# Attention group 0 moved into the last projection tiles and beside the expert routing

### What is the reference?

```python
xn = layernorm(x)
# attention: 32 query heads of 16, 8 key/value heads, causal
q, k, v = rope(xn @ wq), rope(xn @ wk), xn @ wv
s = softmax(q @ k.T / sqrt(16) + mask) @ v @ wo
# experts: the best two of eight for every row
top2 = top_k(xn @ W_gate + b_gate, 2)
g = silu(mean(relu(xn @ W_e[e] + b_e[e]) for e in top2))
x = x + s * g
# second layer: a convolution along the sequence (state space) times silu of a linear layer
x = x + conv(layernorm(x)) * silu(layernorm(x) @ w.T + bias)
```

### What was edited?

Group 0's loads, first pass, second pass and values leave stage B. Its queries and keys are loaded into a buffer of their own (`qt_first`) as soon as the first batch is stored; its ten scores and maxima are dealt over the last four projection tiles (`AHEAD`), all in one bank; the last batch's transposes use one bank instead of two. Its exponentials, selections and values stand among the routing's instructions, and group 1's first pass takes the place that group 0's had there. Sixteen of the 32 place columns are made on ScalarE (Abs, then Relu of 1 - x). In the diff below the sequences of VectorE, ScalarE and TensorE, and the SP queue, come in this order, with the functions for the places ahead of SP. The parts of the expert bias are made in the first batch, the loads of the last experts move to SP, and the stores of the last batch's parts and the output weights' loads go ahead of group 1's maxima in the SP queue. The expert tiles start with group 1.

```diff
-SIZES = [(0, 0, 0, 2, 2)] + [SIX, SIX, EIGHT] * 9 + [SIX, EIGHT, (2, 2, 1, 1, 0), (0,) * GAPS]
+SIZES = [NONE, (0, 0, 0, 2, 2)] + [SIX, EIGHT] * 12 + [SIX, SIX] + [SIX, EIGHT, (2, 2, 1, 1, 0), NONE]
...
+        AHEAD = ((0, 1, 2), (3, 4, 5), (6, 7, 8), (9,))
...
             def sequence(b, more):
...
+                    first = () if more else AHEAD[u]
+                    for n in first[:1]:
+                        maxima(e, 0, 0, n)
+                    if first == AHEAD[-1]:
+                        maxima_parts(e, st, 0, 0)
+                        maxima_rows(e, 0, 0)
                     ahead(b, u, more, 1, low)
                     ahead(b, u, more, 3, moments)
-                    rope(b, u)
+                    rope(b, u, first[1:2])
+                    for n in first[2:]:
+                        maxima(e, 0, 0, n)
...
-            for n in range(3):
-                maxima(e, 0, 0, n)
+            for n in (0, 1):
+                maxima(e, 0, 1, n)
             turned_low(NB - 1, 1)
             dve_slots(e, st)
+            turned_low(NB - 1, 2)
             dve_tiles(e, st)
-            turned_low(NB - 1, 2)
             dve_places(e)
-            for n in range(3, 6):
-                maxima(e, 0, 0, n)
+            for n in (2, 3):
+                maxima(e, 0, 1, n)
+            turned_low(NB - 1, 3)
             dve_tokens(e, st)
-            maxima(e, 0, 0, 6)
+            for n in (4, 5):
+                maxima(e, 0, 1, n)
             dve_rows(e, st)
-            turned_low(NB - 1, 3)
-            for n in range(7, NJ):
-                maxima(e, 0, 0, n)
-            maxima_parts(e, st, 0, 0)
+            for n in range(6, NJ):
+                maxima(e, 0, 1, n)
+            maxima_parts(e, st, 0, 1)
+            maxima_rows(e, 0, 1)
             dve_experts(e, st)
-            maxima_rows(e, 0, 0)
             for n in (0, 1):
-                maxima(e, 0, 1, n)
+                maxima(e, 0, 2, n)
...
             value_columns(NB - 1, TPB - 1)
...
+            for n in (0, 1):
+                exps(e, 0, 0, n)
+            turned_high(NB - 1, 2)
+            for n in range(2, 6):
+                exps(e, 0, 0, n)
+            act_places(e)
+            turned_high(NB - 1, 3)
+            for n in range(6, NJ):
+                exps(e, 0, 0, n)
+            maximum_rows(e, 0, 1, 1)
...
             def sequence(b, more):
                 for u in range(TPB):
+                    if not more:
+                        e.wait_ge(a_xl[u % 2], nth(b, u))
...
+                    first = () if more else AHEAD[u]
+                    for n in first[:1]:
+                        scores_1(e, 0, 0, n)
...
+                        for n in first[1:2] if signal is a_q else first[2:]:
+                            scores_1(e, 0, 0, n)
+                        if first == AHEAD[-1] and signal is a_q:
+                            turn_maxima(e, 0, 0)
...
-            scores(e, (0, 1), (0, 0), (), None)
+            scores(e, (0,), (0, 1), (), None)
...
-            scores(e, (2,), (0, 0), (), None)
+            scores(e, (1,), (0, 1), (), None)
             pe_route(e)
+            scores(e, (), None, (0, 1), (0, 0))
             turn_qk(NB - 1, 2)
-            scores(e, (3, 4, 5), (0, 0), (), None)
+            scores(e, (), None, (2, 3, 4, 5), (0, 0))
+            scores(e, (2,), (0, 1), (), None)
             turn_qk(NB - 1, 3)
+            scores(e, (3, 4), (0, 1), (6, 7), (0, 0))
             pe_back(e)
-            scores(e, (6, 7, 8), (0, 0), (), None)
+            scores(e, (5,), (0, 1), (8, 9), (0, 0))
             pe_tokens(e)
-            scores(e, (9,), (0, 0), (), None)
-            turn_maxima(e, 0, 0)
-            scores(e, (0, 1), (0, 1), (), None)
+            scores(e, (6,), (0, 1), (), None)
+            values(e, 0, 0, ORDER[0])
+            scores(e, (7,), (0, 1), (), None)
+            for j in ORDER[1:3]:
+                values(e, 0, 0, j)
+            scores(e, (8, 9), (0, 1), (), None)
+            values(e, 0, 0, ORDER[3])
+            turn_maxima(e, 0, 1)
+            scores(e, (0, 1), (0, 2), (), None)
...
-            shape = [P, TOPK * NT, P]
-            nc.vector.tensor_tensor(of_place, slot_p.rearrange("p k n -> p (k n)").unsqueeze(2).to_broadcast(shape),
-                                    iota_b[:, :].unsqueeze(1).to_broadcast(shape), ALU.is_equal).then_inc(r_place, 1)
+            shape = [P, ON_DVE, P]
+            nc.vector.tensor_tensor(of_place[:, 0:ON_DVE], slot_p.rearrange("p k n -> p (k n)")[:, 0:ON_DVE].unsqueeze(2).to_broadcast(shape),
+                                    const("iota").unsqueeze(1).to_broadcast(shape), ALU.is_equal).then_inc(r_place, 1)
+
+        def act_places(e):
+
+            a, place_of = nc.scalar, slot_p.rearrange("p k n -> p (k n)")
+            e.wait_ge(r_slots, 1)
+            for n in range(ON_DVE, TOPK * NT):
+                i = a.activation(of_place[:, n], const("iota"), ACT.Abs, bias=place_of[:, n:n + 1], scale=-1.0)
+            i.then_inc(r_place_diff, 1)
+            e.wait_ge(r_place_diff, 1)
+            a.activation(of_place[:, ON_DVE:], of_place[:, ON_DVE:], ACT.Relu, bias=1.0, scale=-1.0).then_inc(r_place_high, 1)
...
             for s in range(2):
                 maximum_rows(e, 0, 0, s)
+            for par in range(2):
+                e.wait_ge(a_kvg[par], NT // 2)
+            for x in (E - 2, E - 1):
+                load_expert(e, x)
             load_stacks(e, 0, 2)
+            for half in range(2):
+                store_parts(e, NB - 1, half)
+            for r in range(R):
+                for g in range(2):
+                    at = VW * r + HD * g
+                    e.dma_start(wo[at:at + HD], wo_d.rearrange("(k g r d) n -> g r d k n", g=2, r=R, d=HD)[g, r]).then_inc(b_wo, 16)
```

More of the change, by code:

```diff
@@ L370, in build @@
         slot_r = take([P, TOPK, NT], U32)
-        slot_p = take([P, TOPK, NT], BF16)
+        slot_p = take([P, TOPK, NT])
         eid_f = take([P, MT])
@@ L380, in build, with turned_x @@
         r_tile = sem("r_tile")
-        r_place = sem("r_place")
+        r_place, r_place_diff, r_place_high, r_slots = sem("r_place"), sem("r_place_diff"), sem("r_place_high"), sem("r_slots")
         r_back = sem("r_back")
         r_tokens, r_slot_rows = sem("r_tokens"), sem("r_slot_rows")
+        ahead_of, count_of = bank[4][:, 0:P], bank[4][:, P:P + E]
+        of_slot, turned_tokens = bank[4][:, 0:2 * MT], bank[4][:, P:P + KB * MT]
+        ON_DVE = TOPK * NT // 2
+        def turned_x(b, u):
+            return ps_t[0 if isinstance(b, int) and b == NB - 1 else u % 2]
+        AHEAD = ((0, 1, 2), (3, 4, 5), (6, 7, 8), (9,))
         block = ctx.enter_context(nc.Block())
@@ L492, in low, with rope @@
                     e.wait_ge(a_kvg[u % 2], at)
-                v.tensor_tensor(xl[:, u % 2].rearrange("p k t -> p (k t)"), ps_t[u % 2][:, :],
+                v.tensor_tensor(xl[:, u % 2].rearrange("p k t -> p (k t)"), turned_x(b, u)[:, :],
                                 xh[:, u % 2].rearrange("p k t -> p (k t)").bitcast(F32), ALU.subtract).then_inc(a_xl[u % 2], 1)
-            def rope(b, u):
+            def rope(b, u, between=()):
                 if due(at := 4 * (nth(b, u) - 1)):
@@ L505, in rope @@
                         v.tensor_tensor(o4, x4, tab.to_broadcast([P, heads, 2, 8]), ALU.mult).then_inc(dve_steps, st.one())
+                    if name == "q":
+                        for n in between:
+                            maxima(e, 0, 0, n)
                 if isinstance(b, int) and (b, u) == (0, 3):
@@ L722, in sp_taps, with bias_parts @@
             e.dma_start(toep[:, :], bass.AP(kpad_d.tensor, P, [[P + D - 1, P], [1, D]])).then_inc(s4_toep, 16)
+        def bias_parts(e, parts):
+            done = [sum(2 * part + 1 for part in range(parts[0]))]
+            e.wait_ge(be_load, 48)
+            for part in parts:
+                rows = slice(32 * part, 32 * part + E)
+                for cut in range(part + 1):
+                    alone(e)
+                    nc.gpsimd.tensor_copy(be3[rows, :], be_f[rows, :]).then_inc(m_be, 1)
+                    done[0] += 1
+                    e.wait_ge(m_be, done[0])
+                    if cut < part:
+                        alone(e)
+                        nc.gpsimd.tensor_tensor(be_f[rows, :], be_f[rows, :], be3[rows, :], ALU.subtract).then_inc(m_be, 1)
+                        done[0] += 1
+                        e.wait_ge(m_be, done[0])
         def pool_a(e, st):
@@ L767, in sequence @@
                     add(b, u)
+                    if not due(b) and u >= 2:
+                        e.wait_ge(a_add[u % 2], 4 * nth(b, u))
+                        bias_parts(e, (0, 1) if u == 2 else (2,))
             for u in range(3):
@@ L837, in sequence @@
                         act_s4_loads(e)
[L838 to L841, removed]
+                    if not due(b) and u >= 2:
+                        load_expert(e, u - 2)
```

(150 more changed lines are left out.)

34 lines of the change are left out of this document (20 added, 14 removed).

### What did one profiled run look like?

The page is one execution under the profiler, slowest core; times in us unless marked ns, Lnnn a source line. Parts: engine busy times, 40 slices in busy tenths (PEclk is TensorE's granted clock), DMA queues, the critical chain, the costliest instruction groups (busy, mean ns, idle before and its releaser), DMA issues.

```text
span 705.2 us, 12244 instructions
## 1 busy us (share of the span) xinstructions
PE 620.0 (88%) x3482; PEld 341.8 (48%) x3506; DVE 567.6 (80%) x1795; ACT 281.4 (40%) x514; POOL 351.6 (50%) x497
## 2 busy tenths in 40 slices
PE   2999973595989998999989999999999899799997
PEld 2888862332334343433433443443334343378886
DVE  4688989665799886798878789889888887479994
ACT  4344310131435443443534444444444343345451
POOL 1855652454655753157565316756235615466630
PEclk9999995578899999999999999999999999999999
DMA  7479893949644735516447146367155517657841
GB/s 246 135 234 291 262 223 98 200 100 226 112 90 97 134 78 84 83 36 122 94 93 121 44 73 95 97 112 125 32 90 98 195 40 215 154 111 195 205 119 75
DMA packets 55085, 92.25 MB, mean 131 GB/s; under 512 B 10072, under 2 KB 22936, under 8 KB 55024
## 3 DMA queue, kind: packets, MB, share of 16 engines
q1 hardware_dynamic: 40258, 63.95, 38.2%
q0 software_dynamic: 8576, 18.62, 13.4%
q10 hardware_dynamic: 6190, 8.94, 5.7%
HBM read 61.53 MB, written 29.43 MB: 129 GB/s over the span
## 4 chain that ended last, share of the span: by engine, by line
PE 47%; DVE 22%; DMA 13%; SPq 9%; issue 5%; POOL 2%; ACT 1%; ACTq 0%; DVEq 0%; POOLq 0%
PE bank L1514 9%; DMA qt<-turned_parts 9%; DVE bank L1253 9%; PE bank L903 7%; PE bank L1924 7%; PE bank L1525 5%; PE bank L1435 5%; PE bank L1929 4%; PE bank L1490 4%; SPq L1146 3%; SPq L1145 3%; DMA qt<-arena 2%; DVE arena L1253 2%; PE bank L1460 2%; DVE m_parts L1266 1%
## 5 line engine op out<-in xcount | busy, mean ns | idle before, releaser
L1253 DVE CUSTOM_DVE_ANT_0 bank<-bank,cst 128x384 f32<-128x384 f32 (+3 forms) x512 | 234.2, 523 | 43.7 <-PE bank L1435 40.8
L1365 ACT ACTIVATE arena<-bank 128x512 f32<-128x512 f32 x320 | 171.4, 599 | 191.4 <-PE bank L1460 165.7
L1182 POOL DMA_INDIRECT arena<-xn_rows,slots_i x156 | 150.4, 964 | 85.3 <-issue 51.8
L1514 PE MATMUL bank<-w_e,arena 128*128 x312 | 164.0, 631 | 4.0 <-issue 4.0
L1169 POOL TENSOR_SCALAR_AFFINE_SELECT arena<-arena 128x512 f32<-128x512 f32 x128 | 80.5, 643 | 158.2 <-ACT arena L1365 158.0
L1435 PE MATMUL bank<-kt,qt 48*128 48x384 f32 (+3 forms) x512 | 119.0, 352 | 14.1 <-DMA qt<-turned_parts 10.0
L1435 PEld LDWEIGHTS bank<-kt,qt 48*128 48x128 f32 x512 | 76.0, 196 | 95.4 <-DVE arena L1253 52.0
L1460 PE MATMUL bank<-qt,kt 50*128 50x512 f32 x256 | 92.8, 466 | 13.5 <-DMA qt<-arena 13.0
L1490 PE MATMUL bank<-arena 128*32 128x512 f32 (+3 forms) x1024 | 85.8, 451 | 0.4 <-ACT arena L1365 0.4
L1514 PEld LDWEIGHTS bank<-w_e,arena 128*128 128x128 f32 x312 | 54.0, 193 | 57.1 <-issue 53.6
L1253 DVE DVE_READ_ACCUMULATOR2_ANT arena<- 128x1 f32 x512 | 72.2, 141 | 0.0
(11 more groups left out here) (163 smaller groups left out, 919.2 us busy)
## 6 DMA issues: line engine op xcount, KB each, us to landing
qt<-turned_parts SPq DMA_DIRECT2D x96, 128.0 KB, 5.3
turned_parts<-qk_parts SPq DMA_DIRECT2D x8, 1280.0 KB, 6.5
expert_rows<-arena SPq DMA_DIRECT2D x39, 256.0 KB
w_e<-in_L_ffn_W_e ACTq DMA_DIRECT2D x32, 256.0 KB, 5.7
kt<-turned_parts SPq DMA_DIRECT2D x96, 64.0 KB, 5.1
arena<-in_L_attn_x SPq DMA_DIRECT2D x16, 256.0 KB, 3.7
xn_rows<-arena SPq DMA_DIRECT2D x16, 256.0 KB, 3.1
w_e<-in_L_attn_x SPq DMA_DIRECT2D x16, 256.0 KB, 3.8
```

Of the source, the lines that this page charges most:

```text
L1182: e.indirect_dma_start(xg[m % 2][:, n * P:(n + 1) * P], None, xn_q, bass.IndirectOffsetOnAxis(ap=slots_i[:, n, m:m + 1], axis=0)).then_inc ...
L1253: i = v.tensor_tensor_reduce(out=part, in0=part, in1=const("mask")[:, S - w:], scale=1.0, scalar=LOWEST, op0=ALU.add, op1=ALU.max, accum_o ...
L1365: a.activation(pt[:, s, first:second + 1:second - first].rearrange("p c r q -> p c (r q)"), S2_BANK[nth_of(NJ, b, h, n) % 3].rearrange("p ...
L1514: i = t.matmul(bank[7], xgt[:, m % 2, k * P:(k + 1) * P], w_e[:, ex[m], k, :], start=False, stop=(k == KB - 1))
```

### How long did it take before?

| | us |
|---|---|
| median of 3 runs | 711.12 (702.46 to 711.98) |
| the profiled execution | 706.96 |
| its span in the trace | 705.2 |
| TensorE busy | 620.0 (88%) |
| VectorE busy | 567.6 (80%) |
| ScalarE busy | 281.4 (40%) |
| GpSimd busy | 351.6 (50%) |

### What did the forecast say?

The prediction took a chain of waits between projections and attention pipeline, not work, as the bound; a gain of 32 us, less 3 to 4 for expert quarters and some 2 for transfers, net about 26, gave 685 us, range 671 to 702.

### Faster or slower?

Change in run time: -1.9%.

| | before | after |
|---|---|---|
| median, same session (10 runs each) | 710.96 us (702.46 to 712.87) | 696.21 us (691.96 to 699.44) |
| ratio | | 0.9806, 95% interval 0.9768 to 0.9844 |
| profiled execution / its span | 706.96 / 705.2 us | 695.5 / 693.8 us |

The account below looks back on a forecast made before the run.

Parts of the forecast that it names:

- the overlap: Group 0's first pass moves into the last four projection tiles, its second beside the routing; group 1's second pass starts 32 us earlier.
- a gain of 32: Group 1's second pass, after the routing, was to start near 143 us instead of 175.
- the same ladder: Chain of waits from projections to attention: 75 us held three passes one behind another, including a 9.51 us wait for maxima.
- the 5 to 6 us that it gave back: Deferred expert quarters, 3 to 4 us in fuller later groups, and some 2 us of transfers crowding.
- its chance of 0.77 for over 2%: The whole kernel was given a chance of 0.77 to become faster by over 2%.
- The projections were to grow by 8 us: Projections, taking in group 0's first pass, were to end 8 us later, at about 108 us.
- The routing was to stay at 26 us: Routing after the projections was to stay about 26 us long, as ScalarE makes half the places between exponentials; row numbers at about 134.
- The quarters deferred: Expert quarters that group 0 used to cover were to cost 3 to 4 us in fuller later groups.
- strongest way to a slower kernel: Waits for maxima stretch the last tiles by 15 us or more, and output weights delay group 1's maxima; about 718 us.

### Why the gain came, and came at half its forecast

**The main cause.** Most of the gain is not the overlap that the change is built around. The new list of expert quarters alone, put into the kernel before with group 0 left where it was, gave a ratio of 0.9877 (0.9826 to 0.9927), 8.7 of the 13.8 us; the whole change gave 0.9806 (0.9768 to 0.9844). With expert tiles already in group 0, the SP queue stood 9.0 us until the first tile could be stored, then issued the output weights for 9.08 us, and group 2's maxima, behind them in the same queue, came late: they were issued some 2.5 us after they were ready and took 9.51 us more to arrive, and TensorE idled 7.79 us. Spreading those weights over later groups, and nothing else, gave 0.9924 (0.9895 to 0.9953): the maxima were there at most 3.7 us after their issue, and 5.4 us (3.3 to 7.4) were gained. So about 5.4 of the 8.7 us go with that wait. What the list earns beyond it is not clear of the noise, and its cause stays open: the first four expert matmuls took 3.62 us at half clock in the kernel before and again with the list alone, so a better clock for them is not it. The Trainium skill, "DMA: Bandwidth & Descriptors", section "Anatomy of one DMA — SWDGE (gpsimd) path", says that DMA engines wait on no semaphore: the wait happens on the issuing sequencer, before dispatch. This trace agrees for SP, with those 9.0 us in which all that stood behind one store stood too.

**What the rest of the change gave.** What is left is some 5 us (13.8 less 8.7; the two intervals overlap slightly, so this size is rough). A nearer comparison gives 6.6 us: in one session the list alone took 696.61 us and the whole change, with only the weights put back to their old place in the queue, 689.99. This holds all that the change does beside the list, group 0's move and the places on ScalarE among it; no run parted them, and none made the change with the old list. Group 1's second pass began at 146.06 instead of 153.96 us. Paid for it: 8.6 us of stretch in the last four projection tiles. The dealing over tiles is needed: with the pass in one stretch behind them the kernel took 702.81 us, a ratio of 0.9932, slower than the list alone.

**The step that failed.** The prediction read 175.11 us in the chain of waits as the start of group 1's second pass, and set its own 143 against it: a gain of 32. The 143 was good (146.06). But 175.11 was group 2; group 1 had begun at 153.96. The term was 7.9 us, not 32. The chain names a line, not a group, and a helper's line serves all 32 groups; counting the exponentials (ten a group) on the timeline would have told. The prediction did see the load that came late behind other transfers of SP, yet took it for part of the same ladder and not as a wait by itself, which a one-line list removes. It had that list only as a cost of 3 to 4 us; by itself the list gained 8.7. So two errors met: 24 us too much for the overlap, and nothing for the list. That the range of 671 to 702 us holds 696 is in good part luck: with 7.9 us in place of 32, and the 5 to 6 us that it gave back, its own sum would have come to some 2 us, or about 709. The direction was right; its chance of 0.77 for over 2% was higher than this sum could bear, and the interval lies on both sides of 2%.

**The other terms.** The projections were to grow by 8 us: the last four tiles grew by 8.6. Another 3.0 us were lost by the twelfth tile (83.14 against 80.12), which was not foreseen. The three kernels that make the bias parts in the first batch ended that tile at 83.1, 81.3 and 82.7 us, the three without at 80.1, 80.4 and 80.4, so the bias parts on GpSimd, or something else that those three share, are suspected of 0.9 to 3.0 us; no run took them out alone. The routing was to stay at 26 us and took 22.0, VectorE's half of the places 2.29 us instead of 4.41. The quarters deferred were to cost 3 to 4 us. Six are deferred by group 2; at 1.91 us for two of them at the full clock that is an estimated 6 us of TensorE's work. With the list alone the lead over the kernel before was 10.9 us at group 2 and 8.9 at the last group, so some 2 us of it were lost.

**The other side.** The prediction's strongest way to a slower kernel had two parts. Scores and maxima that wait for each other were to stretch the last tiles by 15 us or more: they stretched them by 8.6. And weights ahead of group 1's maxima were to hold them up as late as before. They did not: SP had issued all of them at 138.17 us, and the maxima came from VectorE only at 142.1. With the weights put back behind those maxima the changed kernel took 689.99 us, a ratio of 0.9789 (0.9733 to 0.9844), within the noise of the change's 0.9806. A cost of a few us is not ruled out: with the weights behind, the maxima reached TensorE 2.6 us after their issue, with the weights ahead 3.9.

### What carries over to other kernels?

SP issued its DMAs in order: a store that waited 9.0 us for its tile held up every load behind it, and a block of loads just ahead of a small one delayed both its issue and its arrival (9.51 us from issue to use, at most 3.7 without the block). Look for the wait of TensorE that ends in a small load, follow that load's queue back to what stood ahead of it, and try first to move the blocker; here that was one list and most of the gain. Before a chain's row is put into a sum, count on the timeline to which iteration it belongs.

### What did the runs show of the hardware?

The eight loads of the output weights held the SP queue for 6.25 to 9.90 us where they stood in a block right behind the two stores of 1,280 KB, 0.8 to 1.2 us each. Two by two in later groups, with no such store ahead, the same loads took 0.43 us each (median), as the stacks' loads do. So it was what stood ahead of them, most likely the stores, and not their shape, that made them slow; no run moved the stores alone. Sixteen Abs of 128 columns on ScalarE took 4.78 us (299 ns each), a Relu of 2,048 columns 1.91 us, against 2.29 us for the whole other half of the places on VectorE. By the cycle table in the Trainium skill, "VectorE: DVE Perf Modes", section "The TRN2 errata — SBUF-src ops pay a fixed extra latency per instruction", an operation of 128 columns on ScalarE would be estimated at 293 ns (352 cycles at 1.2 GHz). The trace agrees with its 299 ns. TensorE's granted clock was 0.50, the lower of its levels (1.2 GHz), from 130 to 150 us of the changed kernel, with TensorE busy for 15.86 of the 20 us there: what was moved beside the routing ran at half speed. With the weights put back, the clock was 0.84 from 130 to 140 us, and the first eight value matmuls of group 0 took 1.06 us instead of 1.94.
